# The scatters of batch 1 moved from tile 2 to tile 7 in GpSimd's queue of a decoder layer with routed experts

## What was changed

`SCATTER_AT` is the tile of batch 0 ahead of whose accumulation GpSimd issues the eight scatters of batch 1. It was 2 and is 7: the accumulations of tiles 2 to 6 now stand ahead of the scatters in the queue. Nothing else differs, and each instruction keeps its waits.

```diff
         chain_at = {0: [4], 1: [5], 2: [6], 3: [7], 5: [8], 6: [9], 8: [10], 9: [11], 10: [12]}
-        SCATTER_AT = 2
+        SCATTER_AT = 7
```

## The computation

```python
# B = 2 batches, 512 tokens, width 128, 8 experts of width 256, top 2
x = x + linear_attention(layernorm(x))            # with layernorm inside
x = x + cross_attention(layernorm(x), ctx_1024)   # tanh(text + feature) scores, 77 text tokens
h = layernorm(x)
logits = h @ gate_w + gate_b
topv, topi = top_k(logits, 2); probs = softmax(topv)
for e in range(8):
    we = sum(probs * (topi == e))
    z  = (h @ w1[e] + b1[e]) * (h @ w2[e] + b2[e])
    y  = silu(z @ wg[e] + bg[e]) @ w3[e] + b3[e]
    out += we * y
return x + out
```

## Where the time went without the edit

| what | value |
|---|---|
| time, median of 3 | 255.24 us (254.78 to 262.15) |
| the profiled execution | 256.1 us, span 254.1 us |
| TensorE busy | 182.3 us, 72% |
| VectorE, ScalarE busy | 136.3 us, 137.3 us |
| GpSimd busy | 85.5 us, 34% |
| of that, accumulations (L431) | 30, 1559 ns each; idle before them 22.2 us |
| of that, scatters (L419) | 16, 1029 ns each; idle before them 33.1 us |
| first accumulation behind the scatters of batch 1 | starts at 176.14 us |
| weight copies for batch 1's overflow tiles (L344) | 7, issued from 188.97 us |
| VectorE's wait at L1087, ScalarE's at L558 | 6.67 us before 175.95, 6.51 us before 178.78, both put down to an unknown queue |

### Its profile

The page is one execution under the profiler, slowest core; times in us unless marked ns, Lnnn a source line. Parts: engine busy times, 40 slices in busy tenths (PEclk is TensorE's granted clock), DMA queues, the critical chain, the costliest instruction groups (busy, mean ns, idle before and its releaser), DMA issues.

```text
span 254.1 us, 3818 instructions
## 1 busy us (share of the span) xinstructions
PE 182.3 (72%) x1268; PEld 130.2 (51%) x1268; DVE 136.3 (54%) x492; ACT 137.3 (54%) x248; POOL 85.5 (34%) x88
## 2 busy tenths in 40 slices
PE   7569966987089656948586796874899999994000
PEld 7449861442022203123013696874799999993000
DVE  2726899689968898773905755631233333330000
ACT  2220049999879898739460667620346666663000
POOL 3161271002100001057000060067474384777741
PEclk9967997799759979575757899998589999999655
DMA  4699508910000000001514950011859934433342
GB/s 112 125 326 319 157 0 173 237 32 0 1 3 0 0 0 0 3 22 52 155 53 189 395 163 0 4 43 42 181 102 359 370 39 73 53 35 31 31 72 41
DMA packets 27169, 25.38 MB, mean 100 GB/s; under 512 B 2144, under 2 KB 24798, under 8 KB 27118
## 3 DMA queue, kind: packets, MB, share of 16 engines
q1 hardware_dynamic: 21277, 21.24, 27.8%
q0 software_dynamic: 5296, 3.65, 11.1%
q10 hardware_dynamic: 576, 0.26, 0.4%
HBM read 9.62 MB, written 7.39 MB: 67 GB/s over the span
## 4 chain that ended last, share of the span: by engine, by line
PE 44%; DVE 32%; ACT 6%; POOL 4%; issue 4%; another core or an unknown queue 4%; DMA 3%; POOLq 0%; DVEq 0%; ACTq 0%
DVE ring L964 12%; PE bank L769 10%; PE bank L674 10%; PE bank L759 9%; PE bank L780 5%; ACT ring L519 3%; POOL total L431 3%; PE bank L613 3%; DVE stats L872 3%; DMA total<-shared 1%; DMA shared<-in_x_dram 1%; PE bank L720 1%; PE bank L641 1%; PE bank L651 1%
## 5 line engine op out<-in xcount | busy, mean ns | idle before, releaser
L519 ACT ACTIVATE ring<-ring 128x3072 f32<-128x3072 f32 (+1 forms) x20 | 52.7, 2635 | 17.2 <-DVE ring L964 17.2
L674 PE MATMUL bank<-ring,w_pad 128*32 128x512 f32 x308 | 51.5, 787 | 12.4 <-ACT ring L519 12.4
L431 POOL DMA_INDIRECT total<-shared x30 | 46.8, 1559 | 22.2 <-DMA total<-shared 10.8
L964 DVE TENSOR_SCALAR ring<-FT,txtT 128x512 f32<-128x512 f32 x114 | 49.0, 501 | 2.0 <-PE bank L674 1.9
L367 POOL TENSOR_TENSOR rstd<-var_eps,minus_half 128x4 f32<-128x4 f32 x8 | 8.9, 1113 | 93.7 <-DVE var_eps L877 93.7
L674 PEld LDWEIGHTS bank<-ring,w_pad 128*32 128x32 f32 x308 | 10.4, 130 | 42.4 <-issue 25.2
L419 POOL DMA_INDIRECT sent<-hrow,slot x16 | 16.5, 1029 | 33.1 <-DVE slot L1065 15.0
L516 ACT ACTIVATE ring<-FT,txtT 128x512 f32<-128x512 f32 x40 | 26.5, 713 | 0.2
L1116 DVE COPY hT<-bank 128x128 f32<-128x128 f32 x30 | 8.7, 289 | 33.0 <-PE bank L613 29.5
L769 PE MATMUL bank<-shared,wall 128*128 128x128 f32 x128 | 17.3, 278 | 4.2 <-DVE shared L1107 4.2
L769 PE MATMUL bank<-shared,ring 128*128 128x128 f32 x112 | 16.8, 298 | 3.5 <-DVE shared L1107 3.4
(11 more groups left out here) (182 smaller groups left out, 251.0 us busy)
## 6 DMA issues: line engine op xcount, KB each, us to landing
ring<-wall SPq DMA_DIRECT2D x14, 640.0 KB, 4.5
wall<-in_L_ffn_w_dram SPq DMA_DIRECT2D x24, 128.0 KB, 4.9
wall<-in_L_ffn_wg_dram SPq DMA_DIRECT2D x8, 256.0 KB, 4.9
sent<-pad_row SPq DMA_DIRECT2D x2, 975.0 KB, 8.5
shared<-sent SPq DMA_DIRECT2D x2, 780.0 KB, 5.2
total<-pad_row SPq DMA_DIRECT2D x2, 320.0 KB, 6.3
shared<-in_x_dram SPq DMA_DIRECT2D x2, 256.0 KB, 5.2
total<-start_rows SPq DMA_DIRECT2D x2, 256.0 KB, 4.0
```

The costliest lines, as they stand in the source:

```text
L431: nc.gpsimd.indirect_dma_start(out=total[b][side], out_offset=bass.IndirectOffsetOnAxis(ap=hs[:, b, i, TOK:TOK + 1].bitcast(U32), axis=0), ...
L519: nc.scalar.activation(ring[:, slot, 0:n - BY_ACT, :], ring[:, slot, 0:n - BY_ACT, :], ACT.Tanh).then_inc(a["tanh"], 1)
L674: mm = nc.tensor.matmul(bank[7][q * QW:(q + 1) * QW, :], w_pad[:, QW - 1 - row:2 * QW - 1 - row], ring[:, slot, i, :], start=(row == 0), s ...
L964: last = nc.vector.tensor_scalar(ring[:, slot, i, :], FT[:, b, :], txtT[:, b * T + t0 + i:b * T + t0 + i + 1], None, ALU.add)
```

## On the chip

The edit saved 3.1% of the run time.

| | before | after |
|---|---|---|
| time, median of 10 | 256.01 us (254.78 to 262.15) | 248.19 us (246.2 to 249.85) |
| ratio, 95% interval | | 0.9688 (0.9646 to 0.9731) |
| profiled execution, its span | 256.1 us, 254.1 us | 248.77 us, 246.8 us |
| output of tile 6 ready | 164.73 | 163.48 |
| scatters of batch 1 start | 165.98 | 165.61 |

An output counts as ready at the start of its ScalarE row plus its 0.37 us. The kernel is 3.1% faster.

A forecast was written before the change was run, and what follows sets the result against it. From about 176 us GpSimd, not TensorE, was taken to bound the kernel. The closing add of batch 0 coming 5.6 us sooner, with batch 1's pace and the tail unchanged, gave -5.6 us, 249.6 us, range 247.6 to 252.4.

The forecast's parts named there:

- five accumulations into the idle time: GpSimd's queue ahead of batch 1's scatters: accumulations of tiles 2 to 6 go into the idle 15 us.
- scatters 0.7 us later: Batch 1's scatters start at 166.7, as the fifth accumulation starts at about 164.8 and takes 1.55 us.
- the closing add 5.6 us earlier: Closing add of batch 0 on GpSimd: at about 207.8 instead of 213.39.
- the rest as long as before: Batch 1's fifteen accumulations keep their pace, the last at about 237.7, and the tail is as long as before.
- the odd tiles, 11 and 13: GpSimd's accumulations in batch 0: tile 11 at 191.5, tile 13 at about 198.2, landed near 204.
- TensorE should hardly notice: Batch 1's scatters start some 0.7 us later, but their rows are needed only near 195.
- SyncE's copy: Copy of the odd sums after tile 13 lands near 204: 3.7 us, then the closing add at about 207.8.
- The strongest way to the other side: VectorE and ScalarE stalls at 169 to 180 shift with the scatters: 5 us gives 255 to 256, more 258; slower 0.03.

## Afterwards

### Why the prediction was right, and which term was too small

**The main cause.** Before the change GpSimd, the least busy of the computing engines (34%), set the end of this kernel from the scatters on. Its queue waited 15.00 us for the slots of batch 1 while the outputs of tiles 2 to 6 came ready one after another, did these five behind the scatters, and was late for the rest: it started the last accumulation at 243.33 us, 9.8 us after the last output was ready at 233.55. The change put the five into that wait. The closing add of batch 0, behind which batch 1's accumulations stand, moved from 213.39 to 204.97, and the kernel from 256.01 to 248.19 us. From that closing add to the end passed 40.7 to 42.0 us in the kernel before, in the changed one and in four variants that left that add in its place, so whatever reached it reached the end.

**That the queue and not TensorE's chain set the end** was shown from both sides. With only two tiles moved ahead, the chain of tiles was as long as before (31.41 us from tile 6's to tile 13's output) and the kernel 3.6 us faster by the medians (3.1 to 9.2 us by the interval of the ratio). With GpSimd held behind the scatters, the chain was 3.3 us shorter, the closing add 3.4 us later, and the kernel not faster (258.72 against 255.00 us). With the closing add moved behind batch 1's accumulations and nothing else, the kernel was 4.2 us faster by the medians (1.3 to 6.0 by the interval).

**What the prediction said** was: five accumulations into the idle time, scatters 0.7 us later, the closing add 5.6 us earlier, the rest as long as before, 249.6 us. The measured 248.19 us lie in its range of 247.6 to 252.4, 1.4 us below the 249.6. By the profiled pair the 7.3 us of the span are made up so: 1.25 us are gone before tile 6's output, where the two kernels run the same work in the same order of each queue but for GpSimd's accumulations, most likely a difference between executions; 7.17 us between tile 6's output and the closing add (49.03 to 41.86); and 1.12 us are given back behind it.

**The term that was too small** is the 5.6 us by which the closing add was to come sooner; measured from tile 6's output it was 7.17 us. The prediction followed the odd tiles, 11 and 13, to the closing add. It took TensorE's chain to be unmoved ("TensorE should hardly notice") and put tile 11 at 191.5, that is 27.1 us behind the start of tile 6's output row at 164.36. It came 188.31 - 163.11 = 25.2 us behind, 1.9 us sooner, since it starts on its output, and the outputs came 2.2 us sooner. The steps behind it were as forecast: tile 13 6.1 us after tile 11 (forecast 6.7), SyncE's copy 6.4 us later (5.8), the closing add 4.1 us after that (3.8), together 16.7 where 16.3 were written. What released the closing add in the end was the even side, 0.3 us behind the odd one: tile 10's accumulation started on its output at 185.61, tile 12's 6.4 us later, tile 14's 8.0 us after that, each on the landing of the one before, and tile 14 had landed at 204.41 us. That the two sides came out so close was luck for the forecast; it had no term for the even one. Tile 10's output, too, came 2.2 us sooner than before. So about 5 of the 7.2 us belong to the order of the queue and 2.2 to the shorter chain, by this estimate: in the changed kernel later outputs of tiles 10 and 11 would have moved the closing add with them.

**Why the chain got shorter** stays open. VectorE and ScalarE stall on an unknown queue under the scatters, and with the scatters left out these stalls, 5.14, 5.08 and 3.58 us in the changed kernel, vanish and the chain is 6.2 us shorter. The strongest way to the other side in the prediction was that these stalls would begin or last later, as the scatters do; the first two shrank from 6.67 and 6.51 us, and the third stayed (3.54 us before). Starting the scatters 0.6 us later, with the five accumulations still behind them, left the chain as it was (31.37 us), though in an execution that was 1 us slower ahead of the stalls. Keeping all accumulations away from behind the scatters until tile 8's output made it 28.06 us, and the change does the same in part: behind the scatters stands only tile 7 before GpSimd waits for tile 8. That points to the packets directly behind the scatters, but it can't be the whole of it: in the changed kernel the first two stalls ended at 173.30 and 175.47 us, before the first accumulation behind the scatters was issued at 175.79, and they were 1.5 and 1.4 us shorter all the same.

Each chain length is from one execution, and with the closing add moved as well, which changes nothing in this stretch, the chain took 27.96 us, 1.3 us less than in the changed kernel. TensorE's clock mixes in too. Between 168 and 186 us its granted clock was 0.72 before and 0.81 after. Where it stands afterwards does not follow from the length of the wait alone: a group of eight matmuls behind a wait of 3.36 us took 2.08 us before the change, at the lower of the clock's two levels, and the same group behind 3.43 us took 1.16 us, at the upper one, in the kernel with the accumulations held back. The rows, in this order:

```profile
176.72 2.08 PE L769 MATMUL bank<-shared,ring 128*128 128x128 f32 x8 [3.36 <-DVE shared L1107]
...
178.41 1.16 PE L770 MATMUL bank<-shared,ring 128*128 128x128 f32 x8 [3.43 <-DVE shared L1108]
```

How much of the 2.2 us is stall, how much clock and how much chance stays open.

**What the stalls are** was not shown either. The fetch of program code is one candidate: in the changed kernel one packet of 0.02 MB on an instruction queue falls in the microsecond from 175 to 176, and ScalarE goes on at 175.47. Other records speak against it. The packet starts at 175.25 and takes 0.92 us, so ScalarE went on before it had ended; VectorE's stalls, which ended at 173.30 and 177.60, have no packet of an instruction queue within 1 us of their ends; and with the closing add moved as well ScalarE's stall ended at 173.70 us, 2 us before that packet started (175.73). It is not a lack of DMA bandwidth, since from 164 to 176 us GpSimd's packets, the scatters among them, take 18.1% of the DMA engines' time, and in the kernel before, where the stalls were longer, 12.0%. The changed kernel's queues in that stretch:

```profile
q0 software_dynamic: 373, 0.53, 18.1%
q8 instruction: 1, 0.02, 0.5%
```

The Trainium skill (Runtime: NRT & Kernel Launch, Instruction fetch mechanics) says that code is refilled in blocks of 16 KiB by a DMA queue of the engine's own, and that crossing a block is mostly hidden. The packet size, 16384 B, agrees. If these stalls were such fetches, "mostly hidden" would not hold beside indirect scatters: 5.08 and 5.14 us with them, none without. No run here decides it.

**The landings.** While the weights of batch 1 are copied, tile 13's accumulation started 6.1 us behind tile 11's in the changed kernel (7.3 us between tiles 9 and 11 before) and tile 14's 8.0 us behind tile 12's, and the wait for the landing is what keeps GpSimd from catching up once the backlog is gone. The Trainium skill (DMA: Bandwidth & Descriptors, Anatomy of one DMA — SWDGE (gpsimd) path) gives a fixed cost of about 2.0 us for one DMA from GpSimd, mostly the receipt of the write. The trace shows about three times that under the copies, from start to start. Once they were over it shows less: in the kernel before, tile 13's accumulation was issued at 206.41 us and SyncE's copy, which waits for its landing, at 209.66, 3.3 us later.

**What was left.** The changed kernel's GpSimd still started its last accumulation 5.9 us behind the last output. With the closing add of batch 0 taken out from between the two batches this became 0.75 us, and the kernel took 242.58 us, though 1.3 us of that execution's lead were won on the chain of tiles.

### What to carry to other kernels

In a queue that runs in order, look at what stands behind a long wait and was ready before it: here moving five DMAs of 1.55 us from behind a wait of 15.00 us into it made the kernel 7.8 us faster, of which about 5 by the order of the queue, on an engine that was busy a third of the time. Judge such an engine by how late its last instruction is behind the data it needs, not by its busy share. And ask through which gate the lateness travels (here a closing add that waits for landings and a copy), since moving the gate was worth another 5 to 5.6 us.

### What was not expected of the hardware

- Eight indirect scatters of 128 rows each stalled VectorE and ScalarE, whose waiting instructions need nothing of them, for 5.1 us each (5.1 to 6.7 us at VectorE's first stall and 3.7 to 6.9 us at ScalarE's in the seven kernels with scatters), at 18.1% load of the DMA engines by GpSimd's packets; without the scatters there was no stall.
- The same chain of tiles cost 31.4 to 31.5 us in four kernels and 28.0 to 29.2 us in the three where GpSimd had at most one accumulation to issue at once behind the scatters. Each is from one execution, and that the accumulations are the cause is not shown.
- An accumulating indirect DMA of 128 rows landed 3.3 us after its issue once the weight copies were over, and 6.4 and 7.2 us after it (tiles 13 and 12 of the changed kernel) while they ran.
